# Where VectorE makes the low half of the experts' weights in an attention body

**Trace summary.** The page is one execution under the profiler, slowest core; times in us unless marked ns, Lnnn a source line. Parts: engine busy times, 40 slices in busy tenths (PEclk is TensorE's granted clock), DMA queues, the critical chain, the costliest instruction groups (busy, mean ns, idle before and its releaser), DMA issues.

```text
span 538.8 us, 12602 instructions
## 1 busy us (share of the span) xinstructions
PE 492.7 (91%) x2889; PEld 323.2 (60%) x2890; DVE 283.1 (53%) x957; ACT 304.4 (56%) x949; POOL 267.5 (50%) x280
## 2 busy tenths in 40 slices
PE   8998799989999998689999899999999999999972
PEld 4665587767777777445555456565655556556541
DVE  0391578989899989964443233333333333333330
ACT  3455799998999898545333334444443443444430
POOL 8000136888888887856623343433333434343432
PEclk9799899999999999988989999999999999999996
DMA  8930042544453544257997978888888987889872
GB/s 251 295 122 0 1 142 88 167 142 152 158 169 103 189 132 146 81 116 159 178 174 107 144 123 125 132 140 132 127 137 143 130 126 134 126 131 146 135 103 27
DMA packets 159037, 71.85 MB, mean 133 GB/s; under 512 B 127980, under 2 KB 152225, under 8 KB 159009
## 3 DMA queue, kind: packets, MB, share of 16 engines
q1 hardware_dynamic: 134785, 52.66, 43.5%
q0 software_dynamic: 13424, 18.23, 19.8%
q10 hardware_dynamic: 10800, 0.63, 1.7%
HBM read 18.93 MB, written 24.63 MB: 81 GB/s over the span
## 4 chain that ended last, share of the span: by engine, by line
PE 52%; DVE 13%; ACT 10%; DMA 10%; issue 8%; SPq 4%; DVEq 0%; POOLq 0%; POOL 0%; ACTq 0%
PE ps L1080 15%; PE ps L1081 15%; PE ps L1082 15%; ACT prob L615 6%; DMA a_hi<-stage 4%; DMA out<-x,note 3%; PE ps L1071 3%; DVE top L868 2%; DMA x<-in_x 2%; DVE w_lo L805 2%; PE ps L1063 2%; PE ps L1091 1%; DVE x L843 1%; ACT xn L626 1%; SPq L385 1%
## 5 line engine op out<-in xcount | busy, mean ns | idle before, releaser
L1080 PE MATMUL ps<-w_hi,a_hi 128*128 x568 | 188.2, 331 | 14.3 <-DMA a_hi<-stage 9.5
L532 POOL DMA_INDIRECT out<-x,note x71 | 110.7, 1559 | 169.3 <-DMA out<-x,note 75.0
L1081 PE MATMUL ps<-w_lo,a_hi 128*128 x568 | 188.0, 331 | 0.0
L1082 PE MATMUL ps<-w_hi,a_hi 128*128 x568 | 187.8, 331 | 0.0
L891 DVE SCALAR_TENSOR_TENSOR stage<-ps,stage 128x512 f32<-128x512 f32 x71 | 49.1, 691 | 130.1 <-PE ps L1082 121.9
L657 ACT ACTIVATE stage<-stage 128x512 f16<-128x512 f32 x71 | 44.7, 629 | 97.0 <-DVE stage L891 97.0
L1091 PE MATMUL ps<-b_all,pT 128*128 128x264 f32 (+1 forms) x320 | 79.1, 395 | 13.7 <-DVE logit L845 12.5
L1080 PEld LDWEIGHTS ps<-w_hi,a_hi 128*128 128x128 f16 x568 | 56.1, 99 | 56.7 <-issue 21.5
L615 ACT ACTIVATE prob<-ps,bias 128x77 f32<-128x77 f32 x256 | 79.6, 359 | 15.9 <-DVE bias L872 15.7
L1082 PEld LDWEIGHTS ps<-w_hi,a_hi 128*128 128x128 f16 x568 | 56.3, 99 | 37.9 <-issue 1.8
L1081 PEld LDWEIGHTS ps<-w_lo,a_hi 128*128 128x128 f16 x568 | 56.2, 99 | 36.4 <-issue 1.1
(11 more groups left out here) (193 smaller groups left out, 587.0 us busy)
## 6 DMA issues: line engine op xcount, KB each, us to landing
stage<-in_L_ffn_w_kernel SPq DMA_DIRECT2D x16, 512.0 KB, 4.1
x<-in_x SPq DMA_DIRECT2D x4, 1024.0 KB, 11.4
stage<-in_L_ffn_wo_kernel SPq DMA_DIRECT2D x8, 512.0 KB, 3.6
out<-x SPq DMA_DIRECT2D x32, 128.0 KB
expert_rows<-pad SPq DMA_DIRECT2D x11, 136.0 KB, 5.6
a_hi<-expert_rows SPq DMA_TRANSPOSE x71, 2.7
a_hi<-stage SPq DMA_TRANSPOSE x71, 3.4
note<-expert_rows ACTq DMA_DIRECT2D x71, 1.0 KB, 2.4
```

What stands on the lines that cost most here:

```text
L532: nc.gpsimd.indirect_dma_start(out[:, :], bass.IndirectOffsetOnAxis(ap=note_u[:, sl, 1:2], axis=0), yo[:, sl, :], None, compute_op=ALU.add ...
L1080: mm(dst, hi, w_hi_, start=first, stop=False)
L1081: mm(dst, hi, w_lo_, start=False, stop=False)
L1082: return mm(dst, lo, w_hi_, start=False, stop=final)
```

**Starting point.**

- time, median of 3 runs: 538.39 us (535.03 to 541.5)
- profiled execution: 540.71 us, span 538.8 us
- mean granted TensorE clock: 0.970
- PE busy: 492.7 us (91%)
- VectorE (DVE) busy: 283.1 us (53%)
- ScalarE (ACT) busy: 304.4 us (56%)
- GpSimd (POOL) busy: 267.5 us (50%)
- window 118.6 to 203 us (84.40 us, attention): PE, DVE, ACT, POOL busy: 77.80, 76.97, 77.02, 72.49 us
- window 235 to 538 us (303.00 us, experts): PE, DVE, ACT, POOL busy: 282.06, 108.53, 122.01, 122.30 us
- `w_lo` on VectorE (L805): 32 times, 944 ns median, first start 61.5 us, last 226.9 us

**Reference program.**

```python
# x: (4, 1024, 256), ctx: (4, 77, 192), 8 heads of 64
def xattn(x, context, Wq, Wk, Wv, Wo, bo):
    q, k, v = heads(x @ Wq), heads(context @ Wk), heads(context @ Wv)
    attn = softmax(einsum('bhsd,bhld->bhsl', q, k) * 64 ** -0.5)
    return merge(einsum('bhsl,bhld->bhsd', attn, v)) @ Wo + bo

def ffn(x, gate, w0, w1, wo):          # 8 experts, 256 -> 512 -> 256
    top_w, top_i = top_k(x @ gate, 2)
    weights = zeros.at[..., top_i].set(softmax(top_w))
    mult = silu(einsum('ble,neh->blnh', x, w0)) * einsum('ble,neh->blnh', x, w1)
    return einsum('blne,bln->ble', einsum('blnh,nhe->blne', mult, wo), weights)

x = x + xattn(layernorm(x), ctx, Wq, Wk, Wv, Wo, bo)
x = x + ffn(layernorm(x), gate, w0, w1, wo)
```

**Patch.** The three lines that make `w_lo` become a function. In odd bodies it is called where the lines stood, behind the search for the chosen experts' numbers. In even bodies it is called at the end of VectorE's body: behind the routing steps of pair(4), the sums' reciprocal, the residual sum, the maxima and the bias of the next tile, and the last aggregate of the statistics. The number and the shape of the instructions stay.

```diff
+            def lower_weights(ex, quarter):
+                dve.wait_ge(s["w_hi_ready"], ex * 4 + (quarter + 1))
+                v.scalar_tensor_tensor(one(w_lo, ex * 4 + quarter), stage[:, quarter * WPART:(quarter + 1) * WPART], SW,
+                                       one(w_hi, ex * 4 + quarter), ALU.mult, ALU.subtract).then_inc(s["w_lo_ready"], 1)
+
             def body(i, q, live, pair, part):
...
                     for n in range(2):
                         v.max_index(arg8[:, wp, n, :], max8[:, wp, n, :], logit[:, wp, n, :]).then_inc(s["arg8_ready"], 1)
-                if part(-1):
-                    ex, quarter = part(-1)
-                    dve.wait_ge(s["w_hi_ready"], ex * 4 + (quarter + 1))
-                    v.scalar_tensor_tensor(one(w_lo, ex * 4 + quarter), stage[:, quarter * WPART:(quarter + 1) * WPART], SW,
-                                           one(w_hi, ex * 4 + quarter), ALU.mult, ALU.subtract).then_inc(s["w_lo_ready"], 1)
+                if q % 2 == 1 and part(-1):
+                    lower_weights(*part(-1))
                 if pair(4):
...
                         v.tensor_reduce(row_at[:, wp, :, :], row_ch[:, wp, :, :, :], AX.X, ALU.add).then_inc(s["rows_ready"], 1)
+
+                if q % 2 == 0 and part(-1):
+                    lower_weights(*part(-1))
```

**Outcome.** Faster: a run takes 0.65% less time than it did.

| | before | after |
|---|---|---|
| time, median | 536.60 us (532.69 to 543.34, 22 runs) | 533.88 us (528.75 to 541.93, 22 runs) |
| ratio of the times | | 0.9935, 95% interval 0.9912 to 0.9958 |
| span of the profiled execution | 538.8 us | 534.0 us |
| DVE, ACT, POOL busy | 283.1, 304.4, 267.5 us | 284.5, 304.7, 264.3 us |

A forecast was written before the change was run, and what follows sets the result against it. No engine was taken to fill the 10.7 us pair; a loop through VectorE and ScalarE bound the even body. 12 pairs x 0.42 = 5 us, less about 0.5: 538.4 - 4.5 = 533.9 us, range 529.5 to 538.5.

The forecast's parts named there:

- GpSimd's power was hidden by the product and becomes exposed, so the bias comes only about 0.5 us earlier: Even body: without the 0.94 us product in front, the first step needing GpSimd's power starts near 151.6 instead of 152.12.
- The late product is absorbed by VectorE's idle time: Odd body: its first VectorE step comes 0.3 us later; idle times of 0.57 and up to 0.42 us absorb this.
- 0.35 to 0.5 us per pair: Attention stage: gain claimed for each pair of an even and an odd body, which took 10.7 us.
- 12 pairs of 0.42 us, less 0.5 us, make 4.5 us: Attention stage: of sixteen even bodies with the product about 12 pairs gain, 5 us, less about 0.5 us.
- At the end of the stage the order gains nothing and the power is exposed: Two even bodies before the last: VectorE has no idle time because of the early table; may cost 0.4 us each.
- The expert stage keeps its length: Expert stage, which follows the attention stage: no change in its length.
- The way to a slower kernel: Odd body's low half, 0.3 us late, delays scores and next maxima; 0.2 us lost per pair, near 541 us; slower by over 1%: 0.08.

**Why the prediction was right, and which step was off.**

The forecast was 533.9 us, range 529.5 to 538.5, for a kernel that took 538.39 us in the runs then known. Measured were 533.88 us, a ratio of 0.9935 (0.9912 to 0.9958). The change made the kernel faster and stayed within 1%, as forecast. That the two times agree to 0.02 us is luck: the kernel before took 536.60 us in the later runs, 1.8 us less than the forecast started from, and the gain was 2.7 us by the medians and 3.5 us by the ratio instead of 4.5.

**The main cause** is that the row maxima's bias, which ScalarE's eight exponentials wait for, no longer stands behind the 0.94 us product. With the product put behind the routing steps but still ahead of the bias, the kernel was not faster but 0.9% slower than before (ratio 1.0042 to 1.0142), and the part of a pair of bodies in the loop from the odd body's maxima to the even body's took 6.37 us against 6.05 before and 5.39 with the change. The gain shows up in VectorE's idle time in the odd body, where the reciprocal of the exponentials' sums waits for those exponentials: 0.57 us before, 0.55 to 0.58 with the product behind the routing steps, none with the change. The reciprocal, the residual sum and the maxima of the even body moved ahead of the product together with the bias, and which of them would do alone was not tried.

**GpSimd's power was hidden by the product and becomes exposed, so the bias comes only about 0.5 us earlier.** Right in kind and near in size: the bias came 0.6 us earlier in its body. But the power is only about half of what the product had hidden. In the kernel before, a cheap multiplication in the power's place left the attention stretch as it was (145.74 us against 145.43). In the changed kernel it shortened the pair from 10.49 to 10.39 us. So the exposed power costs 0.10 us per pair, not the 0.4 us that the sum took off 0.94 us. Another 0.12 us are the search's: the cast that needs its result starts 0.20 us behind the start of the last search, where the product, which needs nothing of it, had started 0.08 us behind. And the product had taken 0.86 us, not 0.94, from its start to that of the cast.

Of the power's 1.29 us in the trace, 0.57 us are not its own: the same instruction took 0.72 us in the first body that has it, where VectorE does not yet run its subtraction of two arrays beside it.

**The late product is absorbed by VectorE's idle time: 0.57 us in the odd body and up to 0.42 us ahead of the next even one.** This is the step that was mis-sized. The 0.57 us were used up, but the odd body still grew: from the even to the odd maxima took 5.09 us instead of 4.67 in the loop, 4.94 instead of 4.60 in the unrolled bodies. With an instruction of 0.36 to 0.58 us in place of the late product it was 4.71 us in the loop. Behind the even body's bias stands 0.94 us more, ahead of the odd maxima were 0.57 us of idle time, and 0.94 - 0.57 = 0.37 us remain, as 0.34 to 0.42 us measured. In the loop TensorE adds to it: the late low half of the odd body holds up the matmuls ahead of the scores, and the odd maxima wait some 0.14 us for the scores. And the 0.42 us were not there to be had in the loop. This idle time stands only in the first body of each pass of the loop, where it is 0.39 to 0.45 us: with the small rest of the other bodies VectorE idled 0.23 us per pair ahead of the even body's low half before, and still 0.17 us after. Why it stays is open.

**0.35 to 0.5 us per pair.** Measured -0.66 + 0.42 = -0.24 us in the loop, and -0.98 + 0.34 = -0.64 us in the unrolled bodies with routing. The mean of these 11 pairs is 0.35 us, the lower end of the forecast, and neither part lies in it. The difference between the two is in the idle times. In the unrolled bodies both were used up, 0.51 to 0.65 us ahead of the reciprocal and 0.28 to 0.30 us ahead of the even body's low half. In the loop the second one stayed. There VectorE was idle for 7.72 us of 85.77 before and for 5.04 us of 83.90 after, so 0.34 us less per pair, while its busy time grew by 0.10 us per pair:

```profile
115.67:201.44 85.77, 79.07 (x497) 61.66 (x497) 78.05 (x353) 78.39 (x338) 73.18 (x89) 1.00 0.45 150
111.89:195.79 83.90, 79.02 (x498) 61.75 (x497) 78.86 (x353) 78.96 (x337) 72.57 (x89) 1.00 0.45 153
```

The first line is the kernel before, the second the kernel after. The columns are the window, its length, then the busy time of PE, PEld, DVE, ACT and POOL with their instruction counts, the granted clock's share, the DMA share and GB/s. A small part of the loop's idle time is new: in one of two pairs the product starts 0.27 us behind the start of the last aggregate (160.24 to 160.51) and in the other 0.16 us, where it is 0.10 us in the unrolled bodies. The trace has short register operations of VectorE's sequencer at the product's lines in the loop, 0.07 to 0.09 us each; that they are the reason was not tested.

**12 pairs of 0.42 us, less 0.5 us, make 4.5 us.** In the traces 11 pairs gave 3.80 us. The bodies ahead of tile 6 lost 0.20 us and the end of the stage 0.76 us, which leaves 2.84 us.

**At the end of the stage the order gains nothing and the power is exposed, up to 0.4 us for each of two bodies.** Right in kind: the way from tile 28's maxima to the last step of the early table, which the loads of the first expert tiles wait for, took 0.55 us more. There are as many products on it before as after. The cast and the next step stand 0.25 us apart instead of 0.09 in both bodies, which is 0.32 us of it, and the wait for the search adds 0.11 us in each. The 0.21 us more behind the table lie in the loads of the first expert tile, a piece that took from 4.41 to 6.21 us in the profiles of the eight kernels that were run.

**The expert stage keeps its length.** Right: 309.9 and 310.0 us.

**What limits the changed kernel** in the loop is VectorE's own train of instructions with the scores that hang on it, not GpSimd. VectorE is busy 94% of the time there, up from 91%, but so are TensorE and ScalarE (79.02 and 78.96 of 83.90 us), so the share doesn't tell. What tells is the kernel whose even product was shortened by 0.38 to 0.60 us: its pair fell by 0.34 us. The chain of waits of the changed kernel goes through GpSimd in this stretch, piece after piece without a wait for another engine:

```profile
162.62 1.52 POOL expert_rows L475
164.14 0.03 issue
164.17 1.23 POOL prob L505
```

It was tried and isn't the limit: with the odd body's product moved ahead of the two normalisations so that this scatter took 0.96 us instead of 1.52, GpSimd idled up to 0.89 us and the pair stayed at 10.49 us to the hundredth. GpSimd's chain has no gap because VectorE's product holds it up by about as much as it would otherwise idle.

**The way to a slower kernel** that was named, near 541 us with 0.2 us lost per pair through the odd body's late low half, has a true mechanism: TensorE waits up to 0.29 us for it and the odd maxima 0.14 us for the scores. But the gain of the even body is larger.

**What to carry to other kernels.**

Work that nobody soon waits for belongs behind the instruction that the other engine waits for, even on an engine with a full train: here 0.94 us moved gave 0.24 to 0.64 us per pair. Reckon what is left by the next place where the two engines meet: the moved time less the idle time ahead of that place is paid back there. Count an idle time only as often as it occurs: one that stood in every second pair of the loop, and stayed, had been counted for each. And where a chain of waits runs through an engine without a gap, that engine may only be kept level by another; give it room in an experiment before you call it the limit.

**What the runs showed of the hardware.**

VectorE's product, which reads two arrays from SBUF, holds up GpSimd. GpSimd's copy of the token numbers took 0.73 us beside the product and 0.19 us away from it. The issue of the third of a pair's four indirect stores (scatters) took 1.52 us when it began during the product and 0.96 us when it did not; it ended 0.83 us after the product (163.31 to 164.14). In the kernel with the short even product one such scatter took 1.24 us and ended 0.84 us after it. The same holds for the power: 1.29 us beside VectorE's subtraction of two SBUF arrays, which ran from 161.03 to 161.71, and 0.72 us without it; a multiplication of the same shape took 0.76 and 0.20 us.

The Trainium skill, "SBUF — State Buffer", section "Who interferes with whom", says that a VectorE instruction with two SBUF inputs contends with a GpSimd instruction that reads SBUF. The trace agrees for the copy, 0.73 us against 0.19, and it shows the same for an indirect DMA's issue on GpSimd, 1.52 us against 0.96. In this kernel the hold-up moved from one GpSimd instruction to another, and neither decided the time.
